# The test for a redo of two tiles, taken apart into a maximum over the flags and a later register load and branch

## The diff under test

`check` is cut in two. `count`, where `check` stood in VectorE's list, waits for the flags and takes their maximum. `check`, one to three steps of the list later (most often an `n0_max` and a `rank`, in a few places an `n0_max` alone, one or two `rank`, or a pair of `n0_max`; in the last place of the list nothing lies between), waits for that maximum, loads the register, branches and signals `checked`. TensorE's next use of `small` waits for `count` as it waited for the maximum; `c1_out` and `least` wait for `check`, as before.

```diff
-    z_max=("score_max", 1), n0_all=("n0_ready", 1), check=("checked", 2), least=("least_done", 5),
+    z_max=("score_max", 1), n0_all=("n0_ready", 1), count=("counted", 1), check=("checked", 1), least=("least_done", 5),
...
-        rank n0_max rank n0_all rank n0_max*2 rank n0_max rank n0_max rank n0_max rank n0_max rank n0_max rank check
-        n0_max rank n0_max rank n0_max rank n0_max rank n0_max rank n0_max rank n0_max rank o_norm.1 n0_max rank check
-        n0_max least rank n0_max rank n0_max rank n0_max x_add.1 rank ln_stats.z n0_max ln_aggr.z rank ln_scale.z
...
+        rank n0_max rank n0_all rank n0_max*2 rank n0_max rank n0_max rank n0_max rank n0_max rank n0_max rank count
+        n0_max rank check n0_max rank n0_max rank n0_max rank n0_max rank n0_max rank n0_max rank o_norm.1 n0_max rank
+        count n0_max check least rank n0_max rank n0_max rank n0_max x_add.1 rank ln_stats.z n0_max ln_aggr.z rank
...
-        "rank": 491, "n0_max": 257, "n0_all": 9, "check": 62, "o_norm.1": 17, "least": 16, "x_add.1": 5,
+        "rank": 491, "n0_max": 257, "n0_all": 9, "count": 62, "check": 62, "o_norm.1": 17, "least": 16, "x_add.1": 5,
...
-            return "check", key
+            return "count", key
...
-                        elif drain == "check":
-                            q.wait_ge(sem["checked"], before(drain, *of) + 1)
...
+                    elif name == "count":
+                        q.wait_ge(sem["small_full"], after("flag", *key))
+                        vector.tensor_reduce(m.many[:, :], small[0:1, 0:QT * (KC + 1)], AX.X,
+                                             ALU.max).then_inc(sem["counted"], 1)
+
                     elif name == "check":
                         g, pair = key
-                        done, tile = before(name, *key), scan_tile(g, QT * pair)
-                        q.wait_ge(sem["small_full"], after("flag", *key))
-                        if done:
-                            q.wait_ge(sem["checked"], done)
-                        vector.tensor_reduce(m.many[:, :], small[0:1, 0:QT * (KC + 1)], AX.X, ALU.max).then_inc(sem["checked"], 1)
-                        q.wait_ge(sem["checked"], done + 1)
+                        tile = scan_tile(g, QT * pair)
+                        q.wait_ge(sem["counted"], after("count", *key))
                         vector.reg_load(many_reg, m.many[0:1, 0:1])
                         with vector.If(vector.snap(many_reg, min_val=0, max_val=P) > 0):
                             vector.sem_clear(redo)
```

More of the change, by code:

```diff
@@ L122 @@
     dve="""
-        rank n0_max rank n0_all rank n0_max*2 rank n0_max rank n0_max rank n0_max rank n0_max rank n0_max rank check
-        n0_max rank n0_max rank n0_max rank n0_max rank n0_max rank n0_max rank n0_max rank o_norm.1 n0_max rank check
-        n0_max least rank n0_max rank n0_max rank n0_max x_add.1 rank ln_stats.z n0_max ln_aggr.z rank ln_scale.z
-        n0_max rank n0_max rank check n0_max rank n0_max rank n0_max o_norm.0 rank n0_max rank n0_max route_best.z
-        rank n0_max rank x_add.0 n0_max ln_stats.v route_pick.z rank n0_max ln_aggr.v rank check n0_max rank n0_max
@@ new lines @@
+        n0_max rank check n0_max rank n0_max rank n0_max rank n0_max rank n0_max rank n0_max rank o_norm.1 n0_max rank
+        count n0_max check least rank n0_max rank n0_max rank n0_max x_add.1 rank ln_stats.z n0_max ln_aggr.z rank
+        ln_scale.z n0_max rank n0_max rank count n0_max rank check n0_max rank n0_max o_norm.0 rank n0_max rank n0_max
+        route_best.z rank n0_max rank x_add.0 n0_max ln_stats.v route_pick.z rank n0_max ln_aggr.v rank count n0_max
+        rank check n0_max ln_scale.v rank z_add n0_all rank n0_max*2 rank n0_max rank n0_max route_best.v rank n0_max
@@ new lines @@
+        rank z_add count z_max n0_max route_pick.v z_max rank check rank*3 n0_max z_max rank*2 v_add rank n0_max z_max
+        rank v_add n0_max ln_stats.w count n0_max check least n0_max*2 rank n0_max*2 rank ln_aggr.w rank*2 n0_max*2
+        ln_scale.w rank*2 v_add rank*2 v_add count n0_max*2 check o_norm.1 rank n0_max*2 rank*3 n0_max*2 v_add
+        n0_max*2 rank v_add rank n0_max rank n0_max z_max rank count n0_max z_max v_add n0_max check v_add x_add.v
+        ln_stats.u z_max ln_aggr.u n0_max rank ln_scale.u rank o_norm.0 z_max n0_max rank*2 o_norm.2 n0_max*2 n0_all
@@ new lines @@
+        n0_max*2 rank*2 n0_max*2 rank n0_max z_max rank*2 n0_max count z_max n0_max rank check z_max rank n0_max z_max
+        rank n0_max*2 rank n0_max rank*2 n0_max*2 rank n0_max rank count n0_max check least rank n0_max rank n0_max
+        rank n0_max rank*2 o_norm.1 n0_max*2 rank o_norm.2 rank n0_max rank n0_max count n0_max rank check rank n0_max
+        rank n0_max*2 rank z_max rank*2 n0_max z_max rank*2 o_norm.0 n0_max z_max count n0_max rank check o_norm.2
+        z_max n0_max rank n0_max rank n0_max rank n0_all rank n0_max*2 rank n0_max*2 rank n0_max*2 rank n0_max rank
@@ L142 @@
+        count n0_max rank check n0_max rank n0_max rank n0_max rank n0_max rank n0_max rank n0_max rank n0_max count
+        rank check least n0_max rank o_norm.1 n0_max rank n0_max rank o_norm.2 rank x_add.z n0_max rank n0_max*2 rank
+        n0_max rank count rank*2 check n0_max*2 rank n0_max o_norm.0 n0_max rank n0_max rank n0_max rank n0_max rank
+        n0_max rank n0_max count check""",
     pool="""
@@ L257, in streams @@
     of("mark", "mark", [(n,) for n in range(QT * HG * NG)])
-    for name in ("flag", "check"):
+    for name in ("flag", "count", "check"):
         of(name, name, [(g, hh) for g in groups for hh in range(HG)])
```

## What the kernel has to compute

```python
# batch 16, 256 queries, 1601 keys, 16 heads of 8
scores = jnp.einsum('bhqd,bhkd->bhqk', q, k) / SCALE
eff_k = min(TOPK, KV)                      # TOPK = 32
top_scores, top_idx = jax.lax.top_k(scores, eff_k)
w = jax.nn.softmax(top_scores, axis=-1)
top_v = jnp.take_along_axis(v[:, :, None, :, :], top_idx[..., None], axis=3)
out = jnp.einsum('bhqk,bhqkd->bhqd', w, top_v)
```

## Baseline

| | |
|---|---|
| time, median of 3 runs | 5411.18 us (5404.67 to 5429.16) |
| the profiled execution's own time | 5413.86 us |
| its span | 5411.8 us |
| granted TensorE clock, mean | 0.944 |
| TensorE matmul busy | 4664.0 us (86%) |
| VectorE busy | 4333.3 us (80%) |
| ScalarE busy | 4036.6 us (75%) |
| GpSimd busy | 1157.8 us (21%) |

### Its profile

The page is one execution under the profiler, slowest core; times in us unless marked ns, Lnnn a source line. Parts: engine busy times, 40 slices in busy tenths (PEclk is TensorE's granted clock), DMA queues, the critical chain, the costliest instruction groups (busy, mean ns, idle before and its releaser), DMA issues. The chain is left out here.

```text
span 5411.8 us, 110188 instructions
## 1 busy us (share of the span) xinstructions
PE 4664.0 (86%) x34502; PEld 2226.5 (41%) x34502; DVE 4333.3 (80%) x23224; ACT 4036.6 (75%) x5196; POOL 1157.8 (21%) x2648
## 2 busy tenths in 40 slices
PE   5788788999798999979888999997999799988776
PEld 2444334353343535334343534444353343534222
DVE  4458888879978897888889788887878988887772
ACT  1457677879687797868769787876879688787763
POOL 2121122222122222212222222222222122121110
PEclk7889899999999999989999999999999899999887
DMA  4322222223123232322313232222223222121110
GB/s 114 76 71 56 60 63 55 71 59 81 50 63 72 52 74 61 77 53 62 74 44 80 57 77 60 68 69 52 71 60 78 54 62 69 41 61 29 34 28 19
DMA packets 356332, 332.20 MB, mean 61 GB/s; under 512 B 102073, under 2 KB 313148, under 8 KB 355710
## 3 DMA queue, kind: packets, MB, share of 16 engines
q1 hardware_dynamic: 355710, 324.84, 24.5%
HBM read 217.54 MB, written 107.13 MB: 60 GB/s over the span
## 5 line engine op out<-in xcount | busy, mean ns | idle before, releaser
L942 DVE MAX8 cand<-s 128x8 f32<-128x67 f32 (+1 forms) x12288 | 1990.2, 223 | 116.5 <-ACT s L894 67.7
L913 ACT ACTIVATE prob<-wide 128x1024 f32<-128x1024 f32 (+1 forms) x1792 | 1779.2, 1025 | 389.2 <-PE wide L635 187.5
L1028 DVE TENSOR_REDUCE part<-score 128x1 f32<-128x512 f32 (+1 forms) x2048 | 1123.1, 564 | 393.4 <-PE score L594 263.5
L681 PE MATMUL att<-prob,v 128*9 128x256 f32 (+1 forms) x14336 | 1104.7, 388 | 27.1 <-ACT prob L913 25.4
L635 PE MATMUL wide<-q,k_att 128*128 128x256 bf16 (+1 forms) x6656 | 1019.8, 280 | 101.0 <-ACT s L894 52.7
L894 ACT ACTIVATE s<-wide 128x1024 f32<-128x1024 f32 (+1 forms) x1024 | 843.3, 845 | 282.7 <-DVEq L1081 149.8
L903 ACT ACTIVATE below<-wide 128x1024 bf16<-128x1024 f32 (+1 forms) x832 | 828.4, 1024 | 127.5 <-PE wide L635 119.6
L594 PE MATMUL score<-k_scan,q 128*128 128x512 bf16 (+1 forms) x2048 | 667.6, 350 | 203.4 <-DVE part L1028 162.7
L635 PEld LDWEIGHTS wide<-q,k_att 128*128 128x128 bf16 (+1 forms) x6656 | 582.4, 100 | 557.6 <-ACT s L894 144.4
L1270 POOL TENSOR_SCALAR flag<-cand,ends 128x24 bf16<-128x24 f32 x512 | 179.4, 350 | 2471.3 <-DVE ends L967 2222.9
L657 PE MATMUL wide<-below,minus_ident 128*128 128x512 bf16 (+1 forms) x1664 | 504.3, 386 | 96.7 <-ACT below L903 85.5
(11 more groups left out here) (161 smaller groups left out, 5166.4 us busy)
## 6 DMA issues: line engine op xcount, KB each, us to landing
k_scan<-k_stack SPq DMA_DIRECT2D x512, 150.1 KB, 2.7
k_stack<-split_b SPq DMA_DIRECT2D x576, 128.0 KB, 2.4
k_att<-k_stack SPq DMA_DIRECT2D x384, 192.0 KB, 3.4
ctxT<-in_ctx_dram SPq DMA_DIRECT2D x32, 800.5 KB, 5.2
q_stack<-split_b SPq DMA_DIRECT2D x192, 64.0 KB, 2.1
q<-q_stack SPq DMA_DIRECT2D x128, 96.0 KB
self_stack<-split_b SPq DMA_DIRECT2D x192, 64.0 KB, 2.1
k_self<-self_stack SPq DMA_DIRECT2D x64, 96.0 KB
```

The lines of the kernel that those rows point to most:

```text
L681: r = tensor.matmul(att[32 * j:32 * j + HD + 1, 0:S], v[0:kc, c, j0 * HG + j, :], m.prob[n % 3][0:kc, j * S:(j + 1) * S], start=(c == 0), ...
L913: scalar.activation(pr[0:kc, :], ps[0:kc, :], ACT.Exp, scale=SCALE).then_inc(sem["wide_done"], 1)
L942: i = vector.max(cand[:, :, c], s[:, KCUT[c]:KCUT[c + 1]])
L1028: vector.tensor_reduce(m.part[:, QT * hh + qt, c:c + 1], score[i % 2][:, 0:wd], AX.X, ALU.max).then_inc(sem["score_max"], 1)
```

## Measured

Slower: a run takes 1.3% more time than it did.

The changed kernel takes 5485.69 us (median of 4 runs, 5483.93 to 5487.96) beside 5414.56 us for the kernel before: ratio 1.0129, 95% interval 1.0105 to 1.0154. That is 71 us slower, where 20 us faster was forecast, and outside the range.

What follows compares the result with a forecast made beforehand. The prediction took small waits round TensorE, ScalarE and VectorE, no single engine, as the bound: 30 us gained from hidden VectorE stalls less 10 us for later signals, so 20 us off 5411, 5391 us, range 5350 to 5430 us.

Steps and rivals of the forecast that it cites:

- What bounds the kernel: Whole kernel: no single engine bounds it; TensorE is busy 86%, the rest small waits going round TensorE, ScalarE and VectorE.
- The removal of the stall on VectorE: Behind VectorE's 256 maxima: of about 205 us idle at 0.8 us each, 0.4 us each is hidden, some 100 us.
- The wait for the maximum: At each check on VectorE: the semaphore wait on the maximum, part of the 0.8 us idle, goes for certain.
- Its worth: From VectorE to the kernel's end: three tenths of the 100 us hidden reach the end, 30 us gained.
- The delay of the signal: At ScalarE's refill of s: signal up to about 2 us later, 50 new 1 us waits, a fifth counting, 10 us lost.
- The strongest way to the other side: At the checks: little is hidden, and late signals stall ScalarE and through it TensorE in a third, about 5440 us.
- Its other half: In VectorE's queue: the branch empties it wherever it stands, so little is hidden; no separate size.
- ScalarE's longest wait for a check: Before ScalarE refills s: up to 22.9 us, meaning some checks without a redo have little slack.

## Looking back

### Why the prediction was wrong

**The main cause.** The change let each check's signal, which ScalarE needs before it refills a score buffer, come later, and it came late at the one check in 16 where ScalarE had no slack for it. In that place the register load and the branch stood behind five more steps of VectorE's list, and the signal came 4.76 us after the start of the maximum instead of 0.85 us. ScalarE, which may not overwrite the scores before the check has cleared them, stood still for 2.3 to 4.3 us each time that no redo came in between, and TensorE behind it. With this one check put back beside its maximum, and the other 240 left as changed, the kernel took 5418.36 us (ratio to before 1.0003); with this one alone late it took 5479.4 us (1.0119); the changed kernel took 5485.69 us (1.0129). In the traces the 16 steps from this check to the next grew by 70.7 us together, and the two spans differ by 70.2 us.

**What bounds the kernel: right in kind.** The forecast had no single engine as the limit, but small waits that go round three engines, with buffers as the links. The link that decided was named, the four score buffers that ScalarE refills.

**The removal of the stall on VectorE: right in mechanism, too large in sum.** 0.4 us of each stall was taken as hidden, some 100 us over the 256 checks. With all but the critical check behind other steps, the idle time around a check had a median of 0.28 us, against 0.76 us with all beside their maximum, but its sum fell by 53 us only (219 to 166 us), as VectorE stood idle there at part of the checks all the same. The register load of a check begins while earlier arithmetic is still under way. The wait for the maximum, which was to go for certain, stays where the check is near: the load began 0.23 us after the maximum's start, as before, and only the arithmetic went on beside it.

**Its worth: wrong.** Three tenths of the hidden time, 30 us, were to reach the end. With the load and branch behind other steps at all places but the critical one, the kernel took 5418.36 us, with all beside their maximum 5417.59 us: nothing reached the end, although TensorE's waits for VectorE's maxima fell by 30 us (164.8 to 134.8). The factor of three tenths rested on no row. A wait of TensorE's for VectorE in the sum of waits isn't time at the end; it has to be followed on, place by place. There was something to gain, though. With the critical check behind two instructions only, and the others as in the change, the kernel took 5394.4 us, 20 us less than before (0.9961, 0.9947 to 0.9976); with that near check and all others beside their maximum the ratio was 0.9994 (0.9985 to 1.0004). That the first is just the forecast gain is luck: the forecast had no step for either place. Why the others pay only together with the near one stays open; in the trace of the faster kernel 7 of the 23 us gained lie at the near check itself, and 9 us in another place of the period, where steps at a clock of 0.91 (six before) no longer occur.

**The delay of the signal: the step that failed.** The forecast let the signal come up to about 2 us later in all places, with some 50 new waits of 1 us of which a fifth would reach the end: 10 us. Three things were wrong in this. The distance was read from the usual pattern, an `n0_max` and a `rank`, while the list has one place with five steps between. Arrivals of ScalarE were taken as spread at random over the checks, while the schedule repeats: in the kernel before, in one place of 16, the copy began 0.11 us after the signal, the least that occurs, in 12 of 16 periods and never more than 0.92 us after it; in the other places the median was 1.79 us or more. And the fraction that reaches the end was taken as a fifth, while at a link without slack it is all of it: ScalarE's new waits there come to 57 us over the 16 periods, and the rest of the 70.7 us goes with a lower clock.

**The clock: not in the prediction.** In the step behind the critical check TensorE's granted clock was 1.00 in 12 of 16 periods before; after, it was 0.85 or 0.86 in 9 of 16, in steps of 22.5 to 24.2 us where 18.3 us were usual, and below 1.00 in all. With the signal delayed only to 3.2 us, steps with a wait of ScalarE of 1.5 us kept 1.00 and took 19.4 us, those with 2.4 us had 0.92 and took 20.9 us. TensorE's mean clock was 0.944 before and 0.936 after. The Trainium skill, "TensorE: Matmul & The Clock Gate", Part 1, says that this clock is either full or half and is set by how busy TensorE has been lately. The trace agrees: in a step of the changed kernel in which TensorE's arithmetic stood still from 2100.3 to 2103.7 us, the clock was 1.00 up to 2101.4 us and 0.54 in the 6.8 us from there, nearly all of it at the lower level of 1.2 GHz, then 0.98 (columns: time, PE, PEld, DVE, ACT and POOL busy, PEclk, DMA share, GB/s):

```profile
2101.40:2108.20 6.80, 4.47 (x9) 2.90 (x10) 4.67 (x35) 3.54 (x4) 1.47 (x2) 0.54 0.00 0
2098.00:2101.40 3.40, 2.11 (x21) 0.46 (x21) 3.26 (x14) 0.75 (x1) 0.00 (x0) 1.00 0.02 6
2108.20:2121.20 13.00, 12.95 (x82) 9.00 (x82) 8.88 (x46) 8.96 (x14) 3.30 (x7) 0.98 0.35 89
```

**The strongest way to the other side was half right.** It had ScalarE stalled by late signals in a third of the checks, for 5440 us. The sign was right; it took one sixteenth of the checks and a longer wait each. Its other half, that the branch empties the queue wherever it stands and little is hidden, was not what happened: the median stall fell as said.

**One row did show it.** ScalarE's longest wait for a check, 22.9 us, was as long as a whole redo: it was already there when that redo began. That redo was in the critical place. The forecast used it as a hint of little slack somewhere; to look up where would have settled the sign.

### What to carry to other kernels

Before moving a signal later in a static, repeating schedule, take for each place of the period the gap between the signal and the first instruction that it releases: delay was free inside that gap (4.4 us of it in a place with over 20 us) and was paid in full, every period, in the place that had none, with more on top where the clock fell. Put a register load and branch behind its input only as far as the queue runs ahead: here two instructions behind the maximum hid the whole stall and delayed nothing. The kernel with this and the other checks as changed took 5394.4 us against 5414.45 us before; with this alone (5406.47 us against 5408.33 us) the gain was not clear of noise.

### What was not expected of the hardware

- A register load of VectorE runs ahead of the arithmetic in front of it. With two reductions of 0.67 us between it and the maximum it began 0.23 us after the start of the maximum, as with none between; with five steps between, it began at 4.14 us while the last arithmetic instruction in front of it began at 4.40 us. At most four arithmetic instructions in front of it were unfinished. Where two `n0_max` stood between, the signal came at a median of 1.10 us, with a single `rank` at 1.48 us. With the check beside its maximum, load, move and branch took from 0.23 to 0.72 us, the signal followed at 0.86 us.
- A wait of 3.9 us in front of TensorE's work cost about 2 us more than itself, in steps with a granted clock of 0.85; steps with a wait of 1.5 us kept 1.00.
